# The bias and the residual go into the PSUM bank before the output product, and the four engines' calls are reordered

## What was changed

The sum x + bias is now made by VectorE (`begin_sum`) straight into the PSUM bank of the output product, and the first matmul of that product no longer starts the bank afresh (`start=False`), so that it accumulates onto the sum. GpSimd's `bias_rows` and VectorE's sum of product and rows (`attention_rows`) are gone; the statistics and ScalarE's `normalise` read the PSUM bank, and the bank is free for the next user once `normalise` has read it (before: once VectorE had). Each of the four bankB banks is written once by a matmul in the first step. In the key product only the first matmul of a bank has `start=True`. The calls in the steps of TensorE, VectorE, ScalarE and GpSimd stand in another order; so do those in the lists for the last blocks, which are left out here.

```diff
@@ -206,8 +207,15 @@
             return (for_r, for_k) if run.exists() else (for_k, for_r)
-        taken = {"V": o_made, "WO": y_made, "T": zT_copied, "R": tanh_made, "K": relu_made}
+        taken = {"V": o_made, "WO": z_made, "T": zT_copied, "R": tanh_made, "K": relu_made}
+        def bank_free(eng, s, name, index):
+            n = slot_of(name, index) - NBANK
+            at = s if n >= 0 else s.back(1)
+            what, back, i = SLOTS[n % len(SLOTS)]
+            wait(eng, taken[what], at.back(back).count(NT, i + 1))
         pieces = [(0, slice(which, which + 1)) for which in range(3)] + [(c, slice(0, 3)) for c in range(1, NC)]
...
@@ -346,14 +353,8 @@
                     wait(pool, o_made, s.count(NT, tile + 1))
                     pool.tensor_tensor(t[:, tile], t[:, tile], y[:, y_slot(s, tile)], ALU.add).then_inc(y2_made, 1)
-            def bias_rows(s):
-                for tile in (2, 3, 0, 1):
-                    wait(pool, y_loaded[tile], s.count(16, 16))
-                    rows = y[:, y_slot(s, tile)]
-                    pool.tensor_tensor(rows, rows, bo[:], ALU.add).then_inc(y_biased, 1)
             def step(s):
                 first = s.batch is None and s.s == 0
                 if s2.exists():
                     residual(s2, 1)
@@ -363,39 +364,38 @@
                     inverse_std(s2, 1, 1)
                 if s1.exists():
                     inverse_std(s1, 0, 1)
+                    mixed_low(s1, 0, s)
                 att(s, 0)
                 att_low(s, 0)
                 if first:
                     weight_low(W_WO)
-                if s1.exists():
-                    mixed_low(s1, 0, s)
                 att(s, 1)
                 att_low(s, 1)
                 if first:
                     weight_low(W_R)
+                if s1.exists():
+                    mixed_low(s1, 1, s)
                 att(s, 2)
+                if s1.exists():
+                    residual(s1, 0)
                 att_low(s, 2)
                 if first:
                     weight_low(W_K)
-                if s1.exists():
-                    mixed_low(s1, 1, s)
-                    residual(s1, 0)
                 att(s, 3)
                 att_low(s, 3)
                 if first:
                     weight_low(W_V)
                 if s1.exists():
                     inverse_std(s1, 1, 0)
-                bias_rows(s)
...
@@ -463,11 +463,11 @@
                         act.activation(f[:, c], zT[:, c, 0:HALF], ACT.Copy, scale=om_mu[:, which, c:c + 1])\
                             .then_inc(made, 1)
-            def normalise(s, which, half, rows, done):
+            def normalise(s, which, half, source, rows, done):
                 wait(act, ln_shift[which], s.count(NH, half + 1))
                 for i in range(HT):
                     tile = HT * half + i
-                    act.activation(rows(tile), rows(tile), ACT.Identity, bias=shift[:, which, tile:tile + 1],
+                    act.activation(rows(tile), source(tile), ACT.Identity, bias=shift[:, which, tile:tile + 1],
                                    scale=rstd[:, which, tile:tile + 1]).then_inc(done, 1)
             def result_rows(s):
@@ -475,6 +475,9 @@
             def z_rows(s):
                 return lambda tile: y[:, y_slot(s, tile)]
+            def sum_rows(tile):
+                return psum_of("WO", tile)[:]
             def mixed_high(s, half, run):
                 for hi, f, made, hi_made in r_and_k(run, (xr_hi, xr_f, xr_made, xr_hi_made),
@@ -531,66 +534,70 @@
                 if first:
                     weight_high(W_WO)
                 if s1.exists():
-                    normalise(s1, 0, 0, z_rows(s1), z_made)
+                    normalise(s1, 0, 0, sum_rows, z_rows(s1), z_made)
                 exp_key(s, 1)
                 if s.back(2).exists():
-                    normalise(s.back(2), 1, 1, result_rows(s.back(2)), out_made)
+                    normalise(s.back(2), 1, 1, result_rows(s.back(2)), result_rows(s.back(2)), out_made)
                 if s1.exists():
                     copy_zT(s1, 0)
-                    normalise(s1, 0, 1, z_rows(s1), z_made)
                     previous_scaled(s1, 0, s)
-                att_high(s, 0)
+                    normalise(s1, 0, 1, sum_rows, z_rows(s1), z_made)
+                exp_key(s, 2)
+                if s1.exists():
+                    mixed_high(s1, 0, s)
                 exp_gate(s, 1)
                 if first:
                     weight_high(W_R)
-                if s1.exists():
-                    mixed_high(s1, 0, s)
-                exp_key(s, 2)
+                att_high(s, 0)
+                if s1.exists():
+                    copy_zT(s1, 1)
                 exp_gate(s, 2)
+                if s1.exists():
+                    key_square(s1, 0)
                 att_high(s, 1)
                 if first:
                     weight_high(W_K)
                 if s1.exists():
-                    copy_zT(s1, 1)
                     tanh(s1, 0)
-                    key_square(s1, 0)
+                exp_key(s, 3)
+                if s1.exists():
                     previous_scaled(s1, 1, s)
-                if first:
-                    x_high(s.back(-1))
-                att_high(s, 2)
-                exp_key(s, 3)
+                    mixed_high(s1, 1, s)
                 exp_gate(s, 3)
                 if first:
                     weight_high(W_V)
-                if s1.exists():
-                    mixed_high(s1, 1, s)
-                if s.back(-1).exists() and not first:
+                att_high(s, 2)
+                if s1.exists():
+                    tanh(s1, 1)
+                if first:
                     x_high(s.back(-1))
+                if s.back(-1).exists() and (not first):
+                    x_high(s.back(-1))
+                if s1.exists():
+                    key_square(s1, 1)
                 att_high(s, 3)
                 if s1.exists():
-                    normalise(s1, 1, 0, result_rows(s1), out_made)
-                    tanh(s1, 1)
-                    key_square(s1, 1)
+                    normalise(s1, 1, 0, result_rows(s1), result_rows(s1), out_made)
...
@@ -676,14 +683,19 @@
                     tile = HT * half + i
                     dve.bn_aggr(mv[:, which, tile], st[:, which, tile]).then_inc(ln_mean[which], 1)
-            def attention_rows(s, half):
-                for i in range(HT):
-                    tile = HT * half + i
-                    rows = y[:, y_slot(s, tile)]
-                    wait(dve, ready["WO"], s.count(NT, tile + 1))
-                    wait(dve, y_biased, s.count(NT, NT))
-                    dve.tensor_tensor(rows, psum_of("WO", tile)[:], rows, ALU.add).then_inc(y_made, 1)
-                statistics(s, 0, half, lambda tile: y[:, y_slot(s, tile)], y_made)
+            def begin_sum(s, half, run):
+                for tile in range(HT * half, HT * half + HT):
+                    wait(dve, y_loaded[tile], s.count(16, 16))
+                    if s.batch is None and s.s == 0 and tile == 0:
+                        dve.wait_ge(s_bo, 16)
+                    bank_free(dve, run, "WO", tile)
+                    if s.batch is None and s.s == 0:
+                        dve.wait_ge(columns_written, NBANK)
+                    dve.tensor_tensor(psum_of("WO", tile)[:], y[:, y_slot(s, tile)], bo[:], ALU.add)\
+                        .then_inc(sum_begun, 1)
+            def sum_rows(tile):
+                return psum_of("WO", tile)[:]
             def mix(s, half, run):
                 for f, which, scaled, made in r_and_k(run, (xr_f, 0, xr_scaled, xr_made),
@@ -714,49 +726,53 @@
                 return lambda tile: t[:, tile]
             def step(s):
                 first = s.batch is None and s.s == 0
-                denominator(s, 0)
+                if s1.exists():
+                    begin_sum(s1, 0, s)
                 if s2.exists():
                     gated_values(s2, 1)
-                if s1.exists():
-                    attention_rows(s1, 0)
-                if s2.exists():
                     statistics(s2, 1, 1, result_rows(s2), y2_made)
                 if s1.exists():
-                    attention_rows(s1, 1)
+                    statistics(s1, 0, 0, sum_rows, ready['WO'])
+                    begin_sum(s1, 1, s)
+                denominator(s, 0)
                 numerator(s, 0)
                 if s1.exists():
+                    statistics(s1, 0, 1, sum_rows, ready['WO'])
                     mix(s1, 0, s)
                 denominator(s, 1)
                 numerator(s, 1)
                 denominator(s, 2)
+                if s1.exists():
+                    key_low(s1, 0)
                 numerator(s, 2)
                 if s1.exists():
-                    key_low(s1, 0)
                     mix(s1, 1, s)
+                    gated_values(s1, 0)
+                denominator(s, 3)
+                if s1.exists():
```

(122 more changed lines are left out.)

2 lines of the change are left out of this document (1 added, 1 removed).

## The program it belongs to

```python
def _L0_attn_ref(inputs, ...):
    rkv = jnp.einsum('blh,hu->blu', inputs, W_rkv) + b_rkv
    r, k, v = jnp.split(rkv, 3, axis=-1)
    r = jax.nn.sigmoid(r); k = jnp.exp(k); kv = k * v
    u = jnp.concatenate([kv, k], axis=-1)
    ...
    _, y = jax.lax.associative_scan(combine, (a, u), axis=1)   # y[t] = lam * y[t-1] + u[t]
    u1, u2 = jnp.split(y, 2, axis=-1)
    x = (u1 + gamma * kv) / (u2 + gamma * k + 1e-06) * r
    return jnp.einsum('blu,uh->blh', x, W_o) + b_o

def _L0_ffn_ref(x, ...):
    xr = mu_r * x + (1.0 - mu_r) * x_prev      # x_prev: x of the token before
    xk = mu_k * x + (1.0 - mu_k) * x_prev
    r = jax.nn.sigmoid(xr @ W_r.T)
    k_act = jnp.square(jax.nn.relu(xk @ W_k.T))
    return r * (k_act @ W_v.T)

x = _layernorm(x + _L0_attn_ref(x, ...), axis=-1)
x = _layernorm(x + _L0_ffn_ref(x, ...), axis=-1)
```

## Baseline

| what | before |
|---|---|
| time, median of 3 runs | 2697.14 us |
| time of the profiled execution | 2699.09 us |
| its span | 2697.3 us |
| mean granted TensorE clock | 0.987 |
| TensorE busy (PE) | 2560.1 us, 95% |
| VectorE busy (DVE) | 2045.1 us, 76% |
| ScalarE busy (ACT) | 1287.5 us, 48% |
| GpSimd busy (POOL) | 1293.9 us, 48% |
| chain that ended last, by engine | PE 47%, DVE 20%, ACT 13%, issue 12%, POOL 7% |

### Its profile

The page is one execution under the profiler, slowest core; times in us unless marked ns, Lnnn a source line. Parts: engine busy times, 40 slices in busy tenths (PEclk is TensorE's granted clock), DMA queues, the critical chain, the costliest instruction groups (busy, mean ns, idle before and its releaser), DMA issues.

```text
span 2697.3 us, 36409 instructions
## 1 busy us (share of the span) xinstructions
PE 2560.1 (95%) x12800; PEld 2166.3 (80%) x12800; DVE 2045.1 (76%) x2826; ACT 1287.5 (48%) x2255; POOL 1293.9 (48%) x1166
## 2 busy tenths in 40 slices
PE   7899999999999999999999999999999999999997
PEld 5788888878888888888888888888888888888886
DVE  8877778777778777877777777777877777777773
ACT  4445454544454444545454544445454444545454
POOL 3545454454554454454544544545445454454453
PEclk8999999999999999999999999999999999999998
DMA  4001111011010011110111100111101111101010
GB/s 168 16 32 48 32 48 40 24 48 48 32 48 32 33 47 36 44 40 27 46 48 32 48 32 32 47 32 48 40 24 47 48 33 40 39 32 47 32 32 24
DMA packets 57800, 110.89 MB, mean 41 GB/s; under 512 B 7040, under 2 KB 7040, under 8 KB 57088
## 3 DMA queue, kind: packets, MB, share of 16 engines
q1 hardware_dynamic: 57600, 108.31, 12.1%
HBM read 74.73 MB, written 33.55 MB: 40 GB/s over the span
## 4 chain that ended last, share of the span: by engine, by line
PE 47%; DVE 20%; ACT 13%; issue 12%; POOL 7%; DMA 1%; SPq 0%; DVEq 0%; ACTq 0%; POOLq 0%
PE bankB L804 8%; PE bankB L806 7%; PE bankB L805 7%; PE bankA L787 5%; PE bankA L789 5%; PE bankA L788 5%; DVE gate L648 4%; DVE x_lo L607 4%; POOL att_f L316 4%; PE bankB L852 3%; PE bankB L853 3%; PE bankB L854 3%; DVE att_f L659 3%; ACT t L470 2%; ACT xr_f L463 2%
## 5 line engine op out<-in xcount | busy, mean ns | idle before, releaser
L787 PE MATMUL bankA<-x_hi,wrkv_hi 128*128 128x512 f32 x1536 | 606.7, 395 | 26.2 <-DVE x_lo L607 11.4
L788 PE MATMUL bankA<-x_lo,wrkv_hi 128*128 128x512 f32 x1536 | 602.5, 392 | 0.0
L789 PE MATMUL bankA<-x_hi,wrkv_lo 128*128 128x512 f32 x1536 | 601.9, 392 | 0.0
L651 DVE RECIPROCAL gate<-gate 128x512 f32<-128x512 f32 x128 | 429.2, 3353 | 4.4
L316 POOL TENSOR_TENSOR att_f<-att_f,gate 128x512 f32<-128x512 f32 x128 | 205.2, 1603 | 381.5 <-DVE att_f L664 380.7
L320 POOL TENSOR_TENSOR att_lo<-att_f,att_hi 128x512 fp32r<-128x512 f32 x128 | 205.8, 1608 | 358.2 <-ACT att_hi L447 358.2
L787 PEld LDWEIGHTS bankA<-x_hi,wrkv_hi 128*128 128x128 f32 x1536 | 291.1, 190 | 87.8 <-issue 23.1
L852 PE MATMUL bankB<-xk_hi,wk_hi 128*128 128x256 f32 x1024 | 297.4, 290 | 64.7 <-ACT zT L455 58.9
L702 DVE TENSOR_TENSOR ka_lo<-ka_f,ka_hi 128x512 fp32r<-128x512 f32 x128 | 104.6, 817 | 334.4 <-ACT ka_f L509 334.4
L789 PEld LDWEIGHTS bankA<-x_hi,wrkv_lo 128*128 128x128 f32 x1536 | 290.8, 189 | 61.6
L347 POOL TENSOR_TENSOR t<-t,y 128x512 f32<-128x512 f32 x128 | 191.2, 1514 | 304.3 <-DVE t L710 304.3
(11 more groups left out here) (88 smaller groups left out, 5720.3 us busy)
## 6 DMA issues: line engine op xcount, KB each, us to landing
x_f<-in_xT SPq DMA_DIRECT2D x128, 256.0 KB, 4.0
y<-in_x SPq DMA_DIRECT2D x128, 256.0 KB, 2.7
out<-t SPq DMA_DIRECT2D x128, 256.0 KB, 2.0
wrkv_f<-in_w_rkv SPq DMA_DIRECT2D x3, 768.0 KB, 6.3
wo_f<-in_w_o SPq DMA_DIRECT2D x1, 1024.0 KB, 9.7
wr_f<-in_w_r SPq DMA_DIRECT2D x1, 1024.0 KB, 11.6
wk_f<-in_w_k SPq DMA_DIRECT2D x1, 1024.0 KB, 13.6
wv_f<-in_w_v SPq DMA_DIRECT2D x1, 1024.0 KB, 15.6
```

The source lines that it names most:

```text
L651: dve.reciprocal(gate[:, c % 2], gate[:, c % 2]).then_inc(rec_made, 1)
L787: pe.matmul(bank[:], w_hi, x_hi[:, h], start=(h == 0), stop=False)
L788: pe.matmul(bank[:], w_hi, x_lo[:, h], start=False, stop=False)
L789: last = pe.matmul(bank[:], w_lo, x_hi[:, h], start=False, stop=(h == NC - 1))
```

## A guess before measuring

The prediction took TensorE to bound the kernel, with at most 87 us of idle to win. Its sum was 2697 - 58.9 - 18.5 + 16 + 1 = 2637 us, range 2617 to 2674.

## On the chip

Change in run time: -4.1%.

The changed kernel takes 2587.85 us (median of four executions), the kernel before 2698.22 us beside it: a ratio of 0.9589 (95% interval 0.9569 to 0.9609), 110 us less. One of the four executions took 3773.61 us at a mean granted clock of 0.631 and is left out of the ratio; the other three took 2585.54 to 2589.8 us at 0.992 and 0.993.

A forecast was written before the change was run, and what follows sets the result against it.

The forecast's parts named there:

- the 87 us of idle time between start-up and tail: TensorE's idle time in the 2453 us stretch, taken as the most that could be won, since no matmul goes away.
- The two waits, taken at their idle rows of 58.9 and 18.5 us: TensorE's key product on the transposes' copy, 58.9 us, expected gone; value product on ka_lo, 18.5 us, mostly gone.
- 16 us allowed for new waits: Second output tiles waiting for VectorE's sum, and late x_lo, about 1 us slack each: 0.5 us a block over 32 blocks.
- 1 us more for the four matmuls at the start: TensorE at the start: the change adds four first matmuls, counted as 1 us more.
- The way to the other side: VectorE becomes limiter: x_lo and sums late, TensorE waits 3.5 us a block against 2.4 won, 2732 us; slower: chance 0.09.

## Afterwards

### Why the prediction was wrong

**The main cause.** The change took 110 us off because two things on ScalarE no longer stand behind waits for GpSimd: the copy of the second pair of transposes, which frees the bank for the key product, and the key squares of the second half, from which VectorE makes ka_lo, the low part of an operand of the value product. They are called the copy's move and the squares' move below. With these two moves alone in the old kernel it took 2599.93 us (ratio 0.9639, against 0.9589 for the whole change), and with both undone in the changed kernel 2934.34 us (1.0885). With all of the new order but the bias added in the old way it took 2586.75 us (0.9586), and with the sum in PSUM alone 2714.09 us (1.0062). So the order carries the gain, and the sum in PSUM none of it. What the two moves leave to the whole change lies at the ends of the kernel: the thirty steady blocks, counted from the projections of step 1 to those of step 31, take 2370.7 us with the two moves alone and 2370.5 us with the whole change, 2472.1 us before.

**The mechanism was named rightly, the size was not.** The prediction said that two waits of TensorE would go, the key product's for the copy of the transposes and the value product's for ka_lo, and they did. It forecast 60 us less, and 110 us came. It took the 87 us of idle time between start-up and tail for the most that could be won; thirty blocks of that stretch alone gave 101.6 us, so the step that failed first is the price of a stop. Three terms of the sum were mis-sized:

- *The two waits, taken at their idle rows of 58.9 and 18.5 us.* They were worth 101.6 us over thirty blocks (2472.1 to 2370.5 us), 24.2 us more than the rows. The row of a wait starts at the modelled end of the matmul before, 0.39 us after its start, while the pace is 0.23 us; so each stop costs 0.16 us more than its row: 63.0 us ahead of the key product and 23.2 us ahead of the value product from start to start. That makes 8.8 us. A further 10.9 us were slow matmuls behind the stops: the first one behind each stop of the key product (0.23 us for 0.12 us), and half-clock stretches in 4 of 31 blocks. In the kernel before, one such stretch reads:

```profile
1264.40:1267.90 3.50, 3.50 (x19) 3.50 (x18) 3.50 (x2) 0.61 (x2) 0.43 (x1) 0.51 0.00 0
```

The first pair of columns after the window is its length and TensorE's busy time, and the column third from last is the granted clock: 0.51, so 1.2 GHz, while the 2453 us around it read 1.00. A mean over so long a stretch hid it. The last 4.5 us lie in other small restarts of the old kernel and in rounding, and were not taken apart.

- *16 us allowed for new waits*, because the sum for the second output tiles and x_lo come with about 1 us of slack. In the changed kernel the output product waited once for the sum, for 0.5 us, and no block's x_lo wait shows: after start-up the thirty blocks took 79.0 us each, with no gap ahead of either product. The allowance was worth nothing. In the timeline of VectorE in one block of the changed kernel, the second pair of sums ends at 1265.91 us, and the third output product starts at 1266.26:

```profile
1249.52 2.38 DVE L694 TENSOR_TENSOR bankB<-y,bo 128x512 f32<-128x512 f32 x2
...
1263.74 0.70 DVE L678 BATCH_NORM_STATS2 st<-bankB 128x6 f32<-128x512 f32 x1 [1.79 <-PE bankB L818]
...
1264.64 1.27 DVE L694 TENSOR_TENSOR bankB<-y,bo 128x512 f32<-128x512 f32 x2
```

The first of that pair, the one it needs, is through by half of the 1.27 us, at about 1265.3: about 1 us of slack, as estimated, and it held in nearly every block.

- *1 us more for the four matmuls at the start*, as all that happens at the ends. They became 11.6 us shorter. In the first 80 us a wait of 9.9 us for att_lo is gone, and one of 4.8 us for x_lo has become one of 13.6 us; the ends were not taken apart beyond that. The two moves alone left the ends 3.0 us longer than in the kernel before, and the new order with the old bias path made them 9.8 us shorter, so this part belongs to the rest of the new order.

The sum with these: -24.2 us for the first, -16 for the second, -12.6 for the third make 52.8 us more than the 60.4 us forecast, which is the 113.2 us between the spans. The range was too narrow at its lower end for the same reason: 2617 us was about what remained if the two idle rows went and nothing else.

**The way to the other side**, that VectorE becomes the limiter because x_lo and the sums land late (2732 us), did not come in the change: VectorE is busy for 1907 of 2343 us, 81%, and holds nothing up in the steady blocks. A part of the change alone did make the kernel slower, but by another way: with the copy's move alone it took 2736.99 us, because the gap ahead of the value product grew from 23.2 to 89.2 us, and ScalarE's squares stood behind a wait of 11.28 us for GpSimd in the block that was read. VectorE has a part in that: it worked without a break until 1313.9 us there, and GpSimd waited for its numerator(3). But then VectorE itself stood still for 7.58 us until the squares came, and with them moved ahead of that wait the gap is gone.

**Why the two moves work only together.** The copy's move alone made the kernel slower (1.0142), the squares' move alone changed nothing (1.0011), and both saved 97 us. Both waits are released at the end of chains that pass through VectorE, GpSimd and ScalarE once a block. When the copy no longer held TensorE up, TensorE came 2.1 us a block sooner to the value product, whose ka_lo came no sooner, and waited 2.2 us longer there; and the longer stops, up to 3.4 us, brought half-clock stretches that cost another 1.2 us a block (10.9 to 47.7 us in thirty). When only the squares were moved, the key gap stayed (63.9 us), and slow matmuls took back 17.0 of the 23.2 us. So the copy's win went to the other wait, and most of the squares' win to the clock behind the stops that were left. That both chains run through VectorE's fixed order is read from the code and the timelines; it was not tested by making VectorE's work shorter.

The Trainium skill, page "TensorE: Matmul & The Clock Gate", section "Wait — 56ns, not 53.3ns?", gives 426.7 ns from start to start for 512 columns at the slow clock. The trace agrees, with 0.43 us. At the full clock the page has 215.7 ns, and here the pace was 0.227 us; the measured one holds.

### What to carry to other kernels

Price a stop of TensorE from start to start of its matmuls, not by the idle row, and look at the granted clock just behind it: with the squares' move alone 59.9 us of idle rows at about 1.9 us each went with 63.9 us of gaps and 27.9 us of slow matmuls, half as much again. Before removing one of several waits in a block, ask which other chain ends at nearly the same time, and move both: here either alone gave +1.4% and 0%, and both -3.6%. On an engine that serves TensorE, put what TensorE waits for ahead of calls that themselves wait for a third engine, where the data allow it.

### What the runs showed that was not expected

- The granted clock fell to 1.2 GHz after single stops of 3.36 us (copy's move alone, 0.50 in the 5.4 us behind) and also behind stops of only 1.86 us in front of the key product (squares' move alone, 0.51 in 3.3 us), each time after TensorE had been busy without a break at 1.00 for 70 us and more. It did not follow every such stop: by the starts of the matmuls, 4 of 31 key products behind such stops ran in part at half pace in the kernel before, 17 of 31 with the squares' move alone, and 23 of 30 value products behind stops of up to 3.36 us with the copy's move alone. Why the same stop brought more of them once the value product ran without one stays open.
- Taking away GpSimd's bias rows (162.3 us of its busy time) hardly moved what TensorE waits for: with the sum in PSUM alone the gaps ahead of the key and value products were 60.6 and 23.0 us, against 63.0 and 23.2 us.
- The x_lo operations on VectorE took 697 ns each in the mean of the changed kernel and 1302 ns in the kernel before. The runs place this: 1301 ns with the sum in PSUM alone and with the squares' move alone, 1121 ns with the copy's move alone, 1122 ns with both moves, but 695 ns in the new order with the old bias path and 696 ns in the changed kernel with both moves undone. So it comes with the new order of the engines' calls, and neither with the sum in PSUM nor with GpSimd's bias rows.
- A sum of two SBUF operands into a PSUM bank took 957 ns in the mean but 687 ns in the median, as much as the old sum in the mean. Where two came one right after the other at 1264.64 they took 1.27 us, beside small GpSimd operations of 128x2; at another place of the same block, beside GpSimd's att_lo of 128x512, two took 2.38 us. That what GpSimd does beside it makes the difference was not tested.
